# Another sequence for the second half of an attention-to-router stage, and zero products in TensorE's gaps

**Trace summary.** The page is one execution under the profiler, slowest core; times in us unless marked ns, Lnnn a source line. Parts: engine busy times, 40 slices in busy tenths (PEclk is TensorE's granted clock), DMA queues, the critical chain, the costliest instruction groups (busy, mean ns, idle before and its releaser), DMA issues.

```text
span 221.3 us, 4441 instructions
## 1 busy us (share of the span) xinstructions
PE 204.7 (93%) x1234; PEld 176.1 (80%) x1237; DVE 131.2 (59%) x317; ACT 110.8 (50%) x200; POOL 91.5 (41%) x94
## 2 busy tenths in 40 slices
PE   7899999899989999989999999999999999999900
PEld 2578776786868887868999999999999999999900
DVE  1678986689556788885654555554555555455300
ACT  4678667988592454405454345453344543354500
POOL 0000999999820720506544223443324442112340
PEclk9999999999967999999999999999999999999995
DMA  5999970999997110001531122221223211222222
GB/s 174 330 345 357 417 277 1 320 349 353 341 242 128 47 53 0 0 27 29 78 48 26 35 47 47 47 27 24 44 47 47 47 21 26 24 24 28 24 24 24
DMA packets 16940, 25.18 MB, mean 114 GB/s; under 512 B 1601, under 2 KB 13121, under 8 KB 16801
## 3 DMA queue, kind: packets, MB, share of 16 engines
q1 hardware_dynamic: 12080, 18.99, 24.8%
q0 software_dynamic: 4704, 6.03, 17.4%
q10 hardware_dynamic: 144, 0.01, 0.1%
HBM read 20.31 MB, written 4.72 MB: 113 GB/s over the span
## 4 chain that ended last, share of the span: by engine, by line
PE 70%; DMA 7%; issue 6%; DVE 5%; ACT 5%; POOL 3%; SPq 1%; POOLq 0%; DVEq 0%
PE bank L1020 15%; PE bank L1022 15%; PE bank L1021 15%; PE bank L1278 6%; DMA out_rows<-y_w,scatter_idx 3%; PE bank L1164 2%; DMA xg<-xn_rows,gather_idx 2%; ACT xn L439 2%; DMA w_raw<-in_w 2%; PE bank L1250 2%; PE bank L1165 2%; PE bank L1137 2%; PE bank L1047 2%; PE bank L1168 2%; PE bank L1080 2%
## 5 line engine op out<-in xcount | busy, mean ns | idle before, releaser
L377 POOL DMA_INDIRECT out_rows<-y_w,scatter_idx x19 | 30.3, 1594 | 66.3 <-ACT y_w L546 59.9
L1020 PE MATMUL bank<-w2e_hi,hT_hi 128*128 x152 | 44.5, 293 | 0.1
L1022 PE MATMUL bank<-w2e_hi,hT_lo 128*128 x152 | 43.0, 283 | 0.0
L1021 PE MATMUL bank<-w2e_lo,hT_hi 128*128 x152 | 43.0, 283 | 0.0
L948 DVE TENSOR_TENSOR hpre<-bank,be_bc 128x512 f32<-128x512 f32 x38 | 26.1, 691 | 27.4 <-PE bank L1022 25.9
L591 DVE TENSOR_TENSOR hT_lo<-hT_raw,hT_hi 128x512 fp32r<-128x512 f32 x38 | 26.1, 692 | 16.4 <-ACT hT_hi L539 16.4
L1020 PE MATMUL bank<-w1e_hi,xg_hi 128*128 x76 | 30.4, 400 | 0.5 <-DVE xg_lo L591 0.5
L1021 PE MATMUL bank<-w1e_lo,xg_hi 128*128 x76 | 29.8, 392 | 0.0
L1022 PE MATMUL bank<-w1e_hi,xg_lo 128*128 x76 | 29.7, 391 | 0.0
L1020 PEld LDWEIGHTS bank<-w2e_hi,hT_hi 128*128 128x128 f32 x152 | 29.1, 192 | 0.2 <-issue 0.2
L1021 PEld LDWEIGHTS bank<-w2e_lo,hT_hi 128*128 128x128 f32 x152 | 29.2, 192 | 0.0
(11 more groups left out here) (196 smaller groups left out, 356.3 us busy)
## 6 DMA issues: line engine op xcount, KB each, us to landing
w1e_raw<-in_we SPq DMA_DIRECT2D x4, 1024.0 KB, 12.2
w2e_raw<-in_we SPq DMA_DIRECT2D x4, 1024.0 KB, 9.4
x_raw<-in_xT SPq DMA_DIRECT2D x12, 256.0 KB, 5.2
be_bc<-in_be SPq DMA_DIRECT2D x1, 2048.0 KB, 8.5
out_rows<-h SPq DMA_DIRECT2D x2, 512.0 KB, 6.8
xn_rows<-xn SPq DMA_DIRECT2D x2, 512.0 KB, 7.3
w2e_lo<-in_we POOLq DMA_DIRECT2D x2, 512.0 KB, 6.9
w_raw<-in_w SPq DMA_DIRECT2D x6, 128.0 KB, 4.5
```

What stands on the lines that cost most here:

```text
L377: nc.gpsimd.indirect_dma_start(out=out[:, :], out_offset=bass.IndirectOffsetOnAxis(ap=scatter_idx[:, j:j + 1], axis=0), in_=y_w[:, j % 2, ...
L1020: T.matmul(dst, st_hi, mv_hi, start=first, stop=False)
L1021: T.matmul(dst, st_hi, mv_lo, start=False, stop=False)
L1022: return T.matmul(dst, st_lo, mv_hi, start=False, stop=last)
```

**Starting point.**

| what | value |
|---|---|
| runs | 222.13 us median of 3 (221.07 to 222.2) |
| profiled execution | 223.08 us, span 221.3 us |
| TensorE matmul busy | 204.7 us, 93% of the span |
| VectorE, ScalarE, GpSimd busy | 131.2, 110.8, 91.5 us |
| mean granted TensorE clock | 0.972 of full speed |
| share of TensorE in the chain that ended last | 70% |

**Task.**

```python
patches = patchify(x, 16)                           # (64, 16, 768)
h = silu(patches @ W1 + b1) @ W2 + b2               # embedding

u = layernorm(h)                                    # attention
b = (u @ B_w.T) @ C_w.T
s = exclusive_scan(a=sigmoid(log_decay), b=b)       # along the 16 tokens of an image
h = h + sigmoid(u @ gate_w.T + gate_b) * s

v = layernorm(h)                                    # experts
logits = gelu(v @ rW1 + rb1) @ rW2 + rb2            # router, 512 wide
weight, chosen = top_k(softmax(logits), 2)
out = h + sum over the 2 chosen e of
          weight[e] * (gelu(v @ We1[e] + be1[e]) @ We2[e] + be2[e])
```

**Change tried.** Half 1's work between its first statistics and the gather of the first tiles is put into another sequence on each engine. On VectorE both scan steps' `project` and then both `residual` come first, the low part `w2e_low(1, 0)` moves behind the first tiles' map, and groups 6 and 7 are normalised by VectorE; ScalarE normalises 4 and 5 alone, and then copies the transposed half 1 (`xT_high(1)`) before `w2e_negate(1)`. GpSimd computes the inverse deviation of half 1 one expert part earlier. TensorE splits two router blocks into a high and a low pass, spreads the logits among the other products, has `keep_warm(3, 7)` ahead of half 1's transposes and `keep_warm(4, 6)` behind them in place of `keep_warm(2, 6)`, and turns tiles 1 to 3 in the middle of an up-projection.

```diff
@@ -200,3 +200,3 @@
     veps_ok, rstd_ok, shift_ok = sem("veps_ok"), sem("rstd_ok"), sem("shift_ok")
-    xn_ok, rw1_ok = sem("xn_ok"), sem("rw1_ok")
+    xn_ok, xn_dve_ok, rw1_ok = sem("xn_ok"), sem("xn_dve_ok"), sem("rw1_ok")
     xnT_done, xT_hi_ok, xT_ok = sem("xnT_done"), sem("xT_hi_ok"), sem("xT_ok")
@@ -273,3 +273,5 @@
                 sp.dma_start(out[half(k), :].rearrange("(g p) n -> p g n", p=P), h[:, gs, :]).then_inc(h2_stored[k], 16)
-                sp.wait_ge(xn_ok, 4 * (k + 1))
+                sp.wait_ge(xn_ok, 4 + 2 * k)
+                if k == 1:
+                    sp.wait_ge(xn_dve_ok, 2)
                 sp.dma_start(xn_rows[half(k), :].rearrange("(g p) n -> p g n", p=P), xn[:, gs, :]).then_inc(xn_stored[k], 16)
@@ -330,4 +332,4 @@
             w1e_low(2, 1)
-            w1e_low(3, 0)
             inverse_deviation(2)
+            w1e_low(3, 0)
             w1e_low(3, 1)
@@ -434,6 +436,6 @@
 
-            def normalise(k):
+            def normalise(k, count):
 
                 act.wait_ge(shift_ok, k + 1)
-                for g in range(4 * k, 4 * k + 4):
+                for g in range(4 * k, 4 * k + count):
                     nc.scalar.activation(xn[:, g, :], h[:, g, :], ACT.Identity, bias=shift[:, g:g + 1],
@@ -490,27 +492,27 @@
             silu(1, 1)
-            w1e_high(3, 1)
-            normalise(0)
             table(2, ACT.Gelu)
+            normalise(0, 4)
             xT_high(0)
             hT1_copy(1)
-            w2e_high(1, 0)
+            w1e_high(3, 1)
             router(0)
             router(1)
-            w2e_high(0, 0)
-            w2e_high(0, 1)
+            w2e_high(1, 0)
             gates(4)
-            w2e_high(1, 1)
+            w2e_high(0, 0)
             gates(5)
+            w2e_high(0, 1)
             gates(6)
-            w2e_negate(0)
             gates(7)
+            w2e_negate(0)
             router(2)
-            w2e_high(3, 0)
+            w2e_high(1, 1)
             router(3)
-            normalise(1)
-            w2e_negate(1)
+            normalise(1, 2)
             xT_high(1)
-            w2e_high(3, 1)
+            w2e_negate(1)
             router(4)
+            w2e_high(3, 0)
             router(5)
+            w2e_high(3, 1)
             router(6)
@@ -716,5 +718,5 @@
             statistics(2, h_ok)
+            variance(1, statistics(3, h_ok))
             xT_low(0)
             hT1_low(1)
-            variance(1, statistics(3, h_ok))
 
@@ -725,3 +727,2 @@
 
-            w2e_low(1, 0, 1)
             project(4)
@@ -729,8 +730,12 @@
             project(6)
-            residual(2)
             project(7)
-            statistics(2, h2_ok)
+            residual(2)
             residual(3)
+            statistics(2, h2_ok)
             variance(1, statistics(3, h2_ok))
             shifts(1)
+            dve.wait_ge(shift_ok, 2)
+            for g in (6, 7):
+                V.tensor_scalar(xn[:, g, :], h[:, g, :], rstd[:, g:g + 1], shift[:, g:g + 1], ALU.mult,
+                                ALU.add).then_inc(xn_dve_ok, 1)
 
@@ -827,2 +832,3 @@
                 V.tensor_copy(e_of_tile[:, 0:NA], ef_a[:, :]).then_inc(emap_a_ok, 1)
+                w2e_low(1, 0, 1)
                 dve.wait_ge(table_a_done, 1)
@@ -984,4 +990,3 @@
             second_starts()
-            evacuate(1, 1, True, e1)
-            xg_low(2, 0)
+            evacuate(1, 1, True, e1, lambda: xg_low(2, 0))
             second_positions()
@@ -989,4 +994,3 @@
             second_slots()
-            evacuate(2, 0, False, expert_of(2))
-            xg_low(3, 1)
+            evacuate(2, 0, False, expert_of(2), lambda: xg_low(3, 1))
             second_lanes(0)
@@ -1111,3 +1115,6 @@
                     for g in range(4 * k, 4 * k + 4):
-                        pe.wait_ge(xn_ok, g + 1)
+                        if g < 6:
+                            pe.wait_ge(xn_ok, g + 1)
+                        else:
+                            pe.wait_ge(xn_dve_ok, g - 5)
                         ins = T.transpose(bank[T2B[k][c]][:, rows(g % 4)], xn[:, g, c * P:(c + 1) * P], ident)
@@ -1149,3 +1156,3 @@
 
-            def router(n):
+            def router_high(n):
 
@@ -1165,7 +1172,16 @@
                     T.matmul(dst, rw1_lo[:, c, o], xT_hi[:, k, c, :], start=False, stop=False)
-                pe.wait_ge(xT_ok, DC * (k + 1))
+
+            def router_low(n):
+
+                k, rc = divmod(n, RC)
+                o = slice(rc * P, (rc + 1) * P)
                 for c in range(DC):
-                    ins = T.matmul(dst, rw1_hi[:, c, o], xT_lo[:, k, c, :], start=False, stop=c == DC - 1)
+                    pe.wait_ge(xT_ok, DC * k + c + 1)
+                    ins = T.matmul(bank[RB[n]][:, :], rw1_hi[:, c, o], xT_lo[:, k, c, :], start=False, stop=c == DC - 1)
                 ins.then_inc(router_done, 1)
 
+            def router(n):
+                router_high(n)
+                router_low(n)
+
             pe.wait_ge(zero_ok, 1)
@@ -1194,4 +1210,6 @@
             transpose_h(1)
-            router(0)
-            router(1)
+            router_high(0)
+            router_high(1)
+            router_low(0)
+            router_low(1)
             project(4)
@@ -1199,13 +1217,15 @@
             project(6)
-            sum_up(2)
             project(7)
-            router(2)
-            sum_up(3)
-            router(3)
+            sum_up(2)
             logits(0)
+            sum_up(3)
+            router(2)
             logits(1)
+            router(3)
             logits(2)
             logits(3)
+            pe.wait_ge(gate_ok, G)
+            keep_warm(3, 7)
             transpose_xn(1)
-            keep_warm(2, 6)
+            keep_warm(4, 6)
             pe.wait_ge(mask_a_ok, 1)
@@ -1252,3 +1272,3 @@
 
-            def up_proj(i, par, first):
+            def up_proj(i, par, first, inside=False):
 
@@ -1266,4 +1286,4 @@
                     ins.then_inc(up_done, 1)
-                    if first and n == 0:
-                        turn_in(1, 1, 1)
+                    if inside and n == 0:
+                        turn_in(i + 1, 1 - par, (i + 1) // 2 + 1)
 
@@ -1299,6 +1319,6 @@
             for i in range(4):
-                up_proj(i, i % 2, i == 0)
+                up_proj(i, i % 2, i == 0, i <= 2)
                 if i == 0:
                     second_counts()
-                if i >= 1:
+                if i == 3:
                     turn_in(i + 1, (i + 1) % 2, (i + 1) // 2 + 1)
```

More of the change, by code:

```diff
@@ L330, in _ @@
             w1e_low(2, 1)
+            inverse_deviation(2)
             w1e_low(3, 0)
-            inverse_deviation(2)
             w1e_low(3, 1)
@@ L490, in _ @@
             silu(1, 1)
-            w1e_high(3, 1)
-            normalise(0)
             table(2, ACT.Gelu)
+            normalise(0, 4)
             xT_high(0)
             hT1_copy(1)
-            w2e_high(1, 0)
+            w1e_high(3, 1)
             router(0)
             router(1)
+            w2e_high(1, 0)
+            gates(4)
             w2e_high(0, 0)
+            gates(5)
             w2e_high(0, 1)
-            gates(4)
+            gates(6)
+            gates(7)
+            w2e_negate(0)
+            router(2)
             w2e_high(1, 1)
-            gates(5)
-            gates(6)
-            w2e_negate(0)
-            gates(7)
-            router(2)
+            router(3)
+            normalise(1, 2)
+            xT_high(1)
+            w2e_negate(1)
+            router(4)
             w2e_high(3, 0)
-            router(3)
-            normalise(1)
-            w2e_negate(1)
-            xT_high(1)
+            router(5)
             w2e_high(3, 1)
-            router(4)
-            router(5)
             router(6)
@@ L729, in _ @@
             project(6)
+            project(7)
             residual(2)
-            project(7)
+            residual(3)
             statistics(2, h2_ok)
-            residual(3)
             variance(1, statistics(3, h2_ok))
             shifts(1)
+            dve.wait_ge(shift_ok, 2)
+            for g in (6, 7):
+                V.tensor_scalar(xn[:, g, :], h[:, g, :], rstd[:, g:g + 1], shift[:, g:g + 1], ALU.mult,
+                                ALU.add).then_inc(xn_dve_ok, 1)
             def up(ap, n):
@@ L1199, in _ @@
             project(6)
+            project(7)
             sum_up(2)
-            project(7)
+            logits(0)
+            sum_up(3)
             router(2)
-            sum_up(3)
+            logits(1)
             router(3)
-            logits(0)
-            logits(1)
             logits(2)
             logits(3)
+            pe.wait_ge(gate_ok, G)
+            keep_warm(3, 7)
             transpose_xn(1)
-            keep_warm(2, 6)
+            keep_warm(4, 6)
             pe.wait_ge(mask_a_ok, 1)
```

**Forecast.** One cross-engine chain up to the first gather, not TensorE, was taken as the bound; 1.04 and 1.94 us saved, less 0.4 us and VectorE's added work, was put at 2.7 us, giving 219.4 us, range 217.3 to 221.8 us.

**Outcome.** Faster: a run takes 1.2% less time than it did.

| | before | changed |
|---|---|---|
| median of the runs, side by side | 221.63 us (221.07 to 222.2, 4 runs) | 219.65 us (218.9 to 224.73, 4 runs) |
| ratio to before | | 0.9879, 95% interval 0.9835 to 0.9924 |
| profiled execution | 223.08 us, span 221.3 us | 219.86 us, span 218.1 us |

The changed kernel is 1.2% faster, about 2.7 us (0.0121 x 222). The run of 224.73 us was a disturbed one; the ratio leaves it out, the median does not.

The account below looks back on a forecast made before the run.

Parts of the forecast that it names:

- That one chain sets the time: From about 59 to 72 us, half 1's normalisation, transposes, copy, router and VectorE's ranking set the time; TensorE is not the limit.
- The normalisation, 1.04 us: ScalarE's normalisation of four groups takes 2.08 us; moving two groups to VectorE saves 1.04 us.
- The copy no longer behind the rounding and the negation, 1.94 us: On ScalarE, half 1's transposed copy no longer waits behind the expert weight's rounding and negation, saving 1.94 us.
- The zero products ahead of the transposes, 0.4 us lost: On TensorE, the products on zeros ahead of half 1's transposes give back some 0.4 us.
- about 3 us: The copy of transposed half 1 comes about 3 us forward, from the 1.04 and 1.94 us savings on ScalarE.
- the fall of the clock overlaps with VectorE's ranking: From 60 to 70 us, TensorE's clock loss overlaps VectorE's ranking chain, so its recovery adds nothing to the 3 us.
- most of the clock's loss would go: From 60 to 70 us, most of TensorE's clock loss, worth 3.5 us of full-speed work, was expected to go.
- The low part of 1.21 us: On VectorE, just ahead of the gather's indices, a 1.21 us low part costs time; half fits into a table wait.
- The sum itself: All gains and costs together put the first gather, and so the kernel's end, 2.7 us earlier.
- the main term: ScalarE's split normalisation and earlier copy, 1.04 and 1.94 us, bring the copy of transposed half 1 about 3 us forward.
- the statistics of half 1 end no earlier: On VectorE, half 1's statistics gain no time, because both now come behind the last residual.

**Why the prediction was right.**

The main cause of the 2.7 us is ScalarE's part of one chain: half 1's transposed copy came 2.24 us sooner after the statistics (3.26 us in place of 5.50 us), because ScalarE normalises two groups in place of four, and copies before it rounds and negates an expert weight. With just these two things put back, the rest of the change brought nothing: a ratio of 1.0003 (0.9963 to 1.0044). These two alone, on the kernel before, gave 0.9895 (0.9821 to 0.9969), about 2.3 of the 2.7 us; in their profile half 1's router ran at the full clock as well. TensorE's clock does not explain the gain: the profiles of the changed kernel and of the one with the two things put back have the same mean clock, 0.974 and 0.975 of full speed, and spans of 218.1 and 220.8 us; and without the added products on zeros the ratio was 0.9869 (0.9785 to 0.9953).

Point by point:

- That one chain sets the time between half 1's statistics and the first gather, and TensorE is not the limit there: the chain is right, the second half only for the changed kernel, whose chain lies on VectorE. The gather came 13.61 us behind the statistics before and 11.16 us after, and the first expert product started 5.46 us and 5.29 us behind the gather. In the kernel before, TensorE is the limit from the copy on. Its router products of half 1 ran without a gap, at a clock of 0.50 until nearly 69 us, the first tiles' table had to wait behind them, and VectorE stood idle for 1.55 us until the table gave the gather's indices. Behind the table TensorE went on without a wait of over 0.1 us up to the first expert product at 77.52 us. TensorE's first router product and the table, then VectorE's indices, before the change:

```profile
65.07 0.80 PE L1164 MATMUL bank<-xT_hi,rw_hi 128*128 128x512 f32 x1 [0.22 <-ACT xT_hi L386]
...
70.54 1.03 PE L1220 MATMUL bank<-tabrhs_a,ohlo_a 128*128 128x6 f32 x8
```

```profile
71.61 0.17 DVE L830 TENSOR_SCALAR gather_idx<-bank 128x5 int32<-128x5 f32 x1 [1.55 <-PE bank L1220]
```

- The normalisation, 1.04 us: measured 0.99 us, as the part of the copy's delay that remains when the negation is put back too. VectorE takes 0.85 us for the two groups it took over, and this piece now lies in the chain.
- The copy no longer behind the rounding and the negation, 1.94 us: measured 1.26 us. The rest is a wait that took the place of ScalarE's: the copy stood idle for 0.69 us until the transposes came.
- The zero products ahead of the transposes, 0.4 us lost (a price that no row gave): measured 0.04 us (the copy 3.22 us behind the statistics without them, 3.26 us with them). This error makes up for part of the one before: a forecast of "about 3 us" less 0.4 us met 2.24 us.
- That the fall of the clock overlaps with VectorE's ranking and does not add to the gain: right for the changed order. Without the added zero products the clock was 0.50 from 62 to 65 us, in the first part of half 1's router, and the ratio was 0.9869, no worse. For the order before it was wrong: zero products added there, with the clock up when the router began, brought the first gather 1.37 us nearer to the statistics (13.61 - 12.24), though the clock fell again behind it and the time stayed as it was (a ratio of 0.9982).
- That most of the clock's loss would go: in the profile about half of it went and the rest moved. From 60 to 80 us the loss was 3.45 us of full-speed work before (5 x 0.29 + 5 x 0.40) and 1.70 us after (5 x 0.16 + 5 x 0.18). In the profiled execution of the changed kernel the clock was 1.00 from 60 to 70 us and then 0.84 and 0.82 from 70 to 80 us; the first expert product reached the second tile's turn in 2.91 us (76.74 - 73.83) in place of 1.48 us (79.00 - 77.52). That fall begins in the stretch in which TensorE waits for the first gather, busy for 4.21 of 5 us. It does not touch the sum, which did not count on the clock. Run by run, the mean clock in the runs that the ratios rest on was 0.957 to 0.972 for the kernel before (beside the experiments), 0.974 to 0.982 for the changed one, and 0.964 to 0.976 with ScalarE's two parts put back: there it was higher than in most runs of the kernel before, and the time no shorter.
- The low part of 1.21 us just ahead of the indices, half of it on the path: by the trace 0.83 us of it. With it put back ahead of the projections the gather came that much earlier behind the statistics, but the kernel's ratio of 0.9902 (0.986 to 0.9943) is not told apart from 0.9879 (0.9835 to 0.9924), so its price in time is not shown.
- The sum itself. Its terms come to 1.04 + 1.94 - 0.4 = 2.58 us, and to about 2 us less half of the low part, which is not the 2.7 us that it was given as. The gather came 2.45 us earlier (13.61 - 11.16): 2.24 us up to the copy, and 0.21 us from the copy to the gather, which took 8.11 us before and 7.90 us after. Two effects cancel in this second stretch: with the low part put back ahead of the projections it is 7.06 us (10.33 - 3.27), so the low part lengthened it by 0.84 us, and the rest of it is 1.05 us shorter than before. The clock can account for those 1.05 us: on the kernel before, the added zero products alone brought the stretch from 8.11 to 6.74 us. The prediction had put the clock at nothing. So the mechanism of the main term was right, and that the number came out so close is in part luck.
- That the statistics of half 1 end no earlier: right to half a microsecond. From the start of half 1's second embedding layer they took 20.65 us before, and in profiles with the new order 20.13 to 20.78 us.

The profile of the changed kernel is 3.2 us shorter, not 2.7 us. Of that, 0.57 us lies ahead of everything the change touches: half 1's second embedding layer began at 37.80 us before and 37.23 us after. A difference of spans holds such parts, so the experiments were read by distances between two events of one profile.

One part of the change has no effect that shows. Tiles 1 to 3 are now turned in the middle of an up-projection, and no run put that back alone; but from the first up-projection to the gather of the fifth tile it is 15.06 us before, and 14.94, 14.95 and 15.17 us in three profiles of the new order with the clock at 1.00 over that stretch. In a fourth, without the added zero products, it is 15.74 us; there TensorE stood idle for 0.55 us in the first up-projection, until the second tile's gather had landed.

**What to carry to other kernels.**

When a chain crosses engines, look in the timeline at what each engine does just before its link: here 2.1 us of weight preparation stood ahead of a copy that the start of the expert stage waited for, and moving it was worth about half the gain. Count a move only up to the next operand that comes late; of 1.94 us the transposes left 1.26 us. Price the clock by what the chain waits for: a half-clock router held up the first gather of the kernel before, where TensorE was in the chain, and cost nothing in the changed one, where VectorE was. The products on zeros earned no time in either order; in the order before they brought the gather nearer, and a later fall took it back, so look at the whole span for the clock and not only at the stretch that was filled.

**What the runs showed that was not expected.**

The clock's fall had no fixed place, and not every profile had one in this part. In stretches of 2 us, it stood at 0.50, the lower of its two levels (1.2 GHz), between 64 and 68 us in the kernel before and between 74 and 76 us in the changed one; with the negation put back, or the low part, the profile has 1.00 in every stretch from 55 to 100 us, with the same zero products. The Trainium skill, "TensorE: Matmul & The Clock Gate", section "What's actually happening", says that there are two levels and that how busy TensorE has been chooses between them; the traces agree on the levels, 0.50 and 1.00.

A VectorE operation on 128x4 numbers took 0.17 to 0.20 us in two profiles of the new order and 0.79 to 0.82 us in three others, and where it was long half 1's work behind it came half a microsecond later: its projections began 9.15 to 9.18 us behind its second embedding layer in place of 8.53 to 8.55 us. VectorE's and GpSimd's timelines with the zero products undone show it long:

```profile
43.52 0.79 DVE L619 TENSOR_SCALAR veps<-mv 128x4 f32<-128x4 f32 x1
```

```profile
39.40 4.88 POOL L295 TENSOR_TENSOR w1e_lo<-w1e_raw,w1e_hi 128x256 fp32r<-128x256 f32 x7
44.39 1.01 POOL L288 TENSOR_TENSOR rstd<-veps,cst 128x4 f32<-128x4 f32 x1
```

It ends at 44.31 us, 0.03 us behind the end of a GpSimd subtraction (39.40 + 4.88 = 44.28 us); in the changed kernel, where it took 0.20 us, it ended at 43.74 us, 0.02 us behind the end of the last but one of the same subtractions (42.98 + 0.74 = 43.72 us), one of which begins every 0.70 us (4.89 / 7). The short one began 0.18 us ahead of that end, the long one at nearly the start of a subtraction (43.52 and 43.54 us). That reads as a wait for GpSimd that the profile counts as busy time of VectorE; no run here took GpSimd's work away, so it is not shown. The Trainium skill, "SBUF — State Buffer", section "SBUF: two separate sides", says that GpSimd and a VectorE operation in a two-port mode, or with two inputs in SBUF, take a shared pair of ports by an exclusive lock, the other waiting for the whole instruction. These ends agree with it; no run shows which mode this VectorE operation was in.
